# Projections and attention joined into one program per engine, with the first item's maxima behind the last projection chunk

## What was changed

The blocks of `project` and `attend` become one: `project` returns one function per engine, and each engine's program in `attend` calls it first, so that an engine goes on without the end of a block; the semaphore `project_done`, raised when the last stores have landed, holds GpSimd's and ScalarE's attention work. The projections use the same eight PSUM banks as the attention: the token tiles use `mx` and `pv`, the query and key rows `ex`. Item 0's maxima start in `mx` once all token tiles are read; the last chunk's line transposes and the last two `first_rest` come between them. Item 0's operand loads start one chunk earlier (all twelve of the dot kind are issued before the last geo rows of chunk 6); item 1's are split around the transfer of item 0's early maxima, which now goes ahead of three quarters of them. Each operand load of 2n rows becomes two of n rows, without the broadcast source. The gates are made in slots of item 0, the reciprocal in four parts.

```diff
 def load_operands(q, parts, it, to, which=range(2 * LOADS)):
...
-        if side == 0 and not minor:
-            src = parts[kind][0, b, slot + piece, bass.ds(first, n), :].unsqueeze(0).to_broadcast([2, n, T])
-        else:
-            src = parts[kind][side, b, slot:slot + 2, bass.ds(first, n), :]
         row += 0 if minor else 2 * n * piece
-        rows = dst[row:row + 2 * n, :] if kind == GEO else dst[row:row + 2 * n, int(minor), :]
-        q.dma_start(rows, src).then_inc(to[("geo_in", "dot_in")[kind]], 16)
+        for j in range(2):
+
+            from_slot = slot + piece if side == 0 and not minor else slot + j
+            rows = slice(row + j * n, row + (j + 1) * n)
+            to_rows = dst[rows, :] if kind == GEO else dst[rows, int(minor), :]
+            q.dma_start(to_rows, parts[kind][side, b, from_slot, bass.ds(first, n), :])\
+             .then_inc(to[("geo_in", "dot_in")[kind]], 16)
...
@@ project
-        pn = [pb(f"pn{i}", [P, 2, CH]) for i in range(2)]
-        pr = [pb(f"pr{i}", [P, CH]) for i in range(4)]
+        pn = ((mx[:, 0, :], mx[:, 1, :]), (mx[:, 2, :], pv[:, :]))
+        pr = [ex[:, i // 2, (i % 2) * CH:(i % 2 + 1) * CH] for i in range(4)]
...
@@ project, sync
             load_x(NC - 2, 0)
-            stores(NC - 3)
-            load_x(NC - 1, 1)
+            store_v(NC - 3, 0)
+            store_row(NC - 4, 0)
 
             for m in range(NR):
                 q.wait_ge(s_st[m], CPB * 16)
-            for tt in range(TT):
-                q.wait_ge(v_st[tt], CPB * 16)
-
             q.wait_ge(fixed, 2 * FIXES)
+            for tt in range(1, TT):
+                store_v(NC - 3, tt)
+                store_row(NC - 4, tt)
+                if tt % 2:
+                    load(tt // 2)
+            for m in range(4, NR):
+                store_row(NC - 4, m)
+                load(m - 2)
+            load_x(NC - 1, 1)
             for tt in range(TT):
                 store_v(NC - 2, tt)
                 store_row(NC - 3, tt)
-                load_operands(q, parts, 0, sets[0], range(2 * tt, 2 * tt + 2))
+                if tt % 2:
+                    load(4 + tt // 2)
             for m in range(4, NR):
                 store_row(NC - 3, m)
-                load_operands(q, parts, 0, sets[0], range(2 * m, 2 * m + 2))
+                load(2 + m)
             for tt in range(TT):
                 store_v(NC - 1, tt)
                 store_row(NC - 2, tt)
-                load_operands(q, parts, 0, sets[0], range(12 + 2 * tt, 14 + 2 * tt))
+                load(8 + tt)
             for m in range(4, NR):
                 store_row(NC - 2, m)
-                load_operands(q, parts, 0, sets[0], range(12 + 2 * m, 14 + 2 * m))
+            for i in range(LOADS, 2 * LOADS):
+                load(i)
...
             q.dma_start(sets[0]["v"][:, :, :], values[0]).then_inc(sets[0]["v_in"], 16)
             for m in range(NR):
                 store_row(NC - 1, m)
+            load_operands(q, parts, 1, sets[1], range(6))
...
+            q.sem_inc(shared["project_done"], 1)
...
@@ attend, sync
-            load_operands(q, parts, 1, sets[1])
+            rows(0, EARLY, sets[0])
+            load_operands(q, parts, 1, sets[1], range(6, 2 * LOADS))
             q.dma_start(sets[1]["v"][:, :, :], values[1]).then_inc(sets[1]["v_in"], 16)
-            rows(0, EARLY, sets[0])
...
@@ attend, tensor: prologue
+                pe.wait_ge(shared["v_out"], NC * TT)
+                pe.wait_ge(shared["g_out"], NC * TT * 2)
                 for h in range(LEAD, NPV):
                     if MAX_IN[h]:
                         max_tiles_of(-1, static(0), h)
+                    if h == LEAD:
+                        last_lines(NC - 1)
                     if h in TURN:
                         turn(-1, static(0), TURN.index(h))
-
-                        pe.wait_ge(gate_ready, 5)
-                        pe.transpose(pv[0:2 * NC * TT, 0:P], gate[:, :, :].rearrange("p i n -> p (i n)"),
-                                     ident[:, :]).then_inc(gate_turned, 1)
...
@@ attend, vector
             for h in range(LEAD, NPV):
                 if MAX_IN[h]:
                     max_tiles_of(-1, h)
+                if h == LEAD + 1:
+                    for m in range(4, 6):
+                        first_rest(NC - 1, m, False)
                 if h in TURN:
                     turn(-1, TURN.index(h))
-                    gates_()
-                    v.wait_ge(gate_turned, 1)
-                    v.tensor_copy(gts[:, :], pv[0:2 * NC * TT, 0:P]).then_inc(gts_ready, 1)
```

More of the change, by code:

```diff
@@ L64 @@
 LOADS = 12
+LOADED = 2 * LOADS * 16
 VW = 32
@@ L238, in build @@
         fixed = sem("fixed")
-        project(nc, xt, w_qk, b_qk, w_v, w_line, b_v, b_gate, inc, parts, values, sets, fixed,
-                ident, mask_qk, gate_z, wide)
+        shared = {
+            "mp": [sb(f"mp{i}", [P, 2, NKB, NQT]) for i in range(2)], "dull": sb("dull", [P, MX_RING, CH]),
+            "negm": [sb(f"negm{p}", [P, P]) for p in range(2)],
+            "top": [sb(f"top{p}", [P, 2, 2, n]) for p, n in enumerate(PART_BLOCKS)],
+            "high": [sb(f"high{p}", [P, 2, 2, n], BF16) for p, n in enumerate(PART_BLOCKS)],
+            "mrow": [sb(f"mrow{p}", [8 * n, P], BF16) for p, n in enumerate(PART_BLOCKS)],
+            "cleared": sem("cleared"), "wide_ready": sem("wide_ready"), "z_ready": sem("z_ready"),
+            "project_done": sem("project_done"), "v_out": sem("v_out"), "g_out": sem("g_out")}
+        banks = ExitStack()
+        ex = banks.enter_context(nc.psum_tensor("ex", [P, 2, 2 * CH], F32))
+        mx = banks.enter_context(nc.psum_tensor("mx", [P, MX_RING, CH], F32))
+        pv = banks.enter_context(nc.psum_tensor("pv", [P, CH], F32))
+        first = project(nc, sem, xt, w_qk, b_qk, w_v, w_line, b_v, b_gate, inc, parts, values, sets, fixed,
+                        ident, mask_qk, gate_z, wide, shared, ex, mx, pv)
         spare = sets[1]
@@ L260, in build @@
         attend(nc, parts, values, raw, gates, ident, mask_qk, gate_z, wide,
-               out_w, out_b, wg, wu, wd, weights, sets, fixed, rden, x, late)
+               out_w, out_b, wg, wu, wd, weights, sets, fixed, rden, x, late, shared, ex, mx, pv, first)
+        banks.close()
         finish(nc, x, raw, gates, rden, ident, weights, out, late)
@@ L401, with project @@
 FIXES = 4
-def project(nc, xt, w_qk, b_qk, w_v, w_line, b_v, b_gate, inc, parts, values, sets, fixed,
-            ident, mask_qk, gate_z, wide):
+def project(nc, sem, xt, w_qk, b_qk, w_v, w_line, b_v, b_gate, inc, parts, values, sets, fixed,
+            ident, mask_qk, gate_z, wide, shared, ex, mx, pv):
     LN_WRITES = 2
@@ L416, in sb @@
             return ctx.enter_context(nc.sbuf_tensor(name, shape, dt))
[L418 to L422, removed]
         wqk = sb("wqk", [P, NK, 2 * D])
@@ L457, in project @@
         scaled = sem("scaled")
-        v_out = sem("v_out")
-        g_out = sem("g_out")
+        v_out, g_out, cleared, wide_ready = (shared[n] for n in ("v_out", "g_out", "cleared", "wide_ready"))
         v_st = [sem(f"v_st{i}") for i in range(TT)]
@@ L473, in project, with sync @@
         passed = sem("sp_passed1")
-        wide_ready = sem("wide_ready")
         dve = sem("dve")
-        block = ctx.enter_context(nc.Block())
-        @block.sync
-        def _(q):
+        def sync(q):
             q.dma_start(xc[0][:, :, :], xt[0].rearrange("(k p) t -> p k t", p=P)).then_inc(x_in[0], 16)
@@ L526, in _, with load @@
                     stores(c)
+            def load(i):
+                load_operands(q, parts, 0, sets[0], (i,))
             load_x(NC - 2, 0)
-            stores(NC - 3)
-            load_x(NC - 1, 1)
+            store_v(NC - 3, 0)
+            store_row(NC - 4, 0)
             for m in range(NR):
                 q.wait_ge(s_st[m], CPB * 16)
-            for tt in range(TT):
-                q.wait_ge(v_st[tt], CPB * 16)
             q.wait_ge(fixed, 2 * FIXES)
+            for tt in range(1, TT):
[7 more added lines that the diff above has]
+            load_x(NC - 1, 1)
             for tt in range(TT):
@@ L546, in _ @@
                 store_row(NC - 2, tt)
-                load_operands(q, parts, 0, sets[0], range(12 + 2 * tt, 14 + 2 * tt))
+                load(8 + tt)
             for m in range(4, NR):
                 store_row(NC - 2, m)
-                load_operands(q, parts, 0, sets[0], range(12 + 2 * m, 14 + 2 * m))
+            for i in range(LOADS, 2 * LOADS):
+                load(i)
+            for tt in range(TT):
+                q.wait_ge(v_st[tt], CPB * 16)
             q.dma_start(sets[0]["v"][:, :, :], values[0]).then_inc(sets[0]["v_in"], 16)
@@ L557, in _, with gpsimd @@
                 q.wait_ge(s_st[m], NC * 16)
-        @block.gpsimd
-        def _(g):
+            q.sem_inc(shared["project_done"], 1)
+        def gpsimd(g):
             g.memset(ident[:, :], 0.0).then_inc(id_ready, 1)
@@ L570, in _ @@
             for i in range(2):
```

(91 more changed lines are left out.)

## The computation

```python
# shapes: x (2, 2048, 256); 16 heads of 16; hidden size of the last block 768
qkv = (x @ qkv_w + qkv_b) -> q, k, v                      # per head
std_logits = einsum('bhqd,bhkd->bhqk', q, k) * dh ** -0.5
w1, w2 = x_prev @ w1_write, x @ w2_write                  # x_prev: x one token earlier
r1, r2 = x @ w1_read, x @ w2_read                         # 4 numbers a head
write_lines, read_lines = exterior(w1, w2), exterior(r1, r2)   # 6 numbers a head, unit length
geo_logits = einsum('bqhi,bkhi->bhqk', read_lines, write_lines @ J6) * inc_scale
std_attn, geo_attn = causal softmax of each
std_out, geo_out = std_attn @ v, geo_attn @ (x @ geo_w + geo_b)
gate = mean over heads of sigmoid(x @ gate_w + gate_b)
a = ((1 - gate) * std_out + gate * geo_out) @ out_w + out_b
x = layernorm(x + a)
x = layernorm(x + down(silu(gate_proj(x)) * up(x)))
```

## Where the time went without the edit

| | |
|---|---|
| median of 3 runs | 1713.91 us (1712.94 to 1715.13) |
| profiled execution, its own time | 1713.8 us |
| its span | 1712.1 us |
| granted TensorE clock, mean | 0.967 |
| PE busy | 1597.8 us (93%) |
| DVE busy | 1073.9 us (63%) |
| ACT busy | 1196.7 us (70%) |
| POOL busy | 334.2 us (20%) |

### Its profile

One profiled execution on the slowest core, in us unless ns is written; L12 is line 12 of the kernel. 1 busy time (PEld: TensorE's weight loads), 2 busy tenths in 40 slices (PEclk: granted clock), 3 DMA queues, 4 the chain that ended last, 5 costly groups with the idle time before them and its releaser, 6 DMA issues. The chain is left out here.

```text
span 1712.1 us, 31671 instructions
## 1 busy us (share of the span) xinstructions
PE 1597.8 (93%) x11809; PEld 560.2 (33%) x11809; DVE 1073.9 (63%) x2580; ACT 1196.7 (70%) x1409; POOL 334.2 (20%) x479
## 2 busy tenths in 40 slices
PE   8997269999999999999999999999999989999997
PEld 4554112222222222222222222222222235555564
DVE  4885386766677676776777667677676335544433
ACT  2442208999999999999998999999999951211211
POOL 4442311212121121211211112111121323211000
PEclk9998658999999999999999999999999999999999
DMA  5884521321212212122121221212213023222000
GB/s 172 249 252 154 184 73 42 89 90 50 89 51 69 73 50 72 50 69 73 49 83 52 69 73 50 73 49 69 74 54 114 22 82 132 74 74 86 12 13 25
DMA packets 95579, 140.31 MB, mean 82 GB/s; under 512 B 6352, under 2 KB 64528, under 8 KB 93360
## 3 DMA queue, kind: packets, MB, share of 16 engines
q1 hardware_dynamic: 94208, 135.08, 23.9%
q0 software_dynamic: 624, 2.75, 0.6%
q10 hardware_dynamic: 576, 0.28, 0.1%
HBM read 81.96 MB, written 55.61 MB: 80 GB/s over the span
## 5 line engine op out<-in xcount | busy, mean ns | idle before, releaser
L1234 ACT ACTIVATE prob<-ex 128x1024 f32<-128x1024 f32 (+1 forms) x1152 | 1055.4, 976 | 127.6 <-PE ex L1053 110.6
L1253 DVE TENSOR_REDUCE mp<-mx 128x1 f32<-128x512 f32 x768 | 493.1, 685 | 201.9 <-PE mx L1091 201.8
L1148 PE MATMUL pv<-prob,va 128*32 128x512 f32 (+3 forms) x5120 | 588.4, 541 | 1.7 <-POOL prob L1021 0.4
L1021 POOL TENSOR_SCALAR_AFFINE_SELECT prob<-prob 128x256 f32<-128x256 f32 (+1 forms) x384 | 185.4, 483 | 966.5 <-ACT prob L1234 961.5
L1059 PE MATMUL ex<-dq,dk 34*128 34x512 bf16 (+7 forms) x2560 | 335.8, 348 | 7.9 <-ACT prob L1234 2.2
L1250 DVE CUSTOM_DVE_ANT_0 dull<-mx,mask_qk 128x128 f32<-128x128 f32 (+3 forms) x512 | 223.2, 488 | 98.4 <-PE mx L1091 98.2
L1091 PE MATMUL mx<-dk,dq 64*128 64x512 bf16 (+3 forms) x1280 | 227.6, 357 | 17.9 <-issue 10.4
L1053 PE MATMUL ex<-gq,gk 38*128 38x512 bf16 (+3 forms) x1280 | 218.9, 355 | 10.0 <-DMA dq<-mrow 8.7
L1053 PEld LDWEIGHTS ex<-gq,gk 38*128 38x128 bf16 x1280 | 56.5, 93 | 417.7 <-ACT prob L1234 363.4
L1148 PEld LDWEIGHTS pv<-prob,va 128*32 128x32 f32 x5120 | 108.5, 108 | 232.8 <-issue 186.6
L1577 ACT ACTIVATE sg<-pg 128x512 f32<-128x512 f32 x48 | 28.7, 597 | 219.4 <-PE pg L1517 219.1
(11 more groups left out here) (108 smaller groups left out, 906.7 us busy)
## 6 DMA issues: line engine op xcount, KB each, us to landing
values<-vn SPq DMA_DIRECT2D x32, 512.0 KB, 5.2
va<-values SPq DMA_DIRECT2D x16, 1024.0 KB, 18.6
raw<-on SPq DMA_DIRECT2D x64, 256.0 KB
parts_dot<-sp SPq DMA_DIRECT2D x32, 384.0 KB, 5.4
dq<-parts_dot SPq DMA_DIRECT2D x96, 128.0 KB
dk<-parts_dot SPq DMA_DIRECT2D x96, 128.0 KB
parts_geo<-sp SPq DMA_DIRECT2D x16, 288.0 KB, 5.4
gq<-parts_geo SPq DMA_DIRECT2D x96, 48.0 KB
```

Of the source, the lines that this page charges most:

```text
L1021: g.affine_select(out=cut, in_=cut, compare_op=ALU.is_ge, fill=0.0, base=0, pattern=[[0, nb], [1, P]], channel_multiplier=-1).then_inc(mas ...
L1148: last = pe.matmul(pv[blk * VW:(blk + 1) * VW, CH - w:CH], sets[which]["v"][:, kb, blk * VW:(blk + 1) * VW], prob[UNIT_AT[s, j, kind] % NP ...
L1234: act.activation(prob[n % NPROB][:, :].rearrange("p (b c) -> p b c", b=2)[:, :, 0:w], ex[:, n % 2, :].rearrange("p (b c) -> p b c", b=2)[: ...
L1253: return v.tensor_reduce(out=to, in_=source, axis=AX.X, op=ALU.max)
```

## On the chip

Faster: a run takes 3.1% less time than it did.

| | before | after |
|---|---|---|
| median | 1714.52 us | 1661.38 us (4 runs, 1661.14 to 1662.08) |
| ratio to the kernel before | | 0.9693 (95% interval 0.9678 to 0.9707) |
| span of the profiled execution | 1712.1 us | 1659.4 us |
| granted TensorE clock, mean | 0.967 | 0.981 |

What follows compares the result with a forecast made beforehand. No engine was full where the change acts; the last chunk waited for DMA. First scores 41 us earlier, 1 us given back in item 0, then TensorE-bound attention unchanged: 1674 us, range 1664 to 1690.

Steps and rivals of the forecast that it cites:

- three steps: Up to item 0's first scores: transposes near 181 us, maxima right behind, then about 8 us; first scores near 218, not 259.
- how much of the stall would go: Last chunk: half of ScalarE's 35.4 us of store waits goes, line transposes near 181 us instead of 199 (18 us).
- Maxima under the tail: After the last line transposes: maxima no longer wait 12 us for the block's end; they take 27 us plus some 2.
- From the turn to the first scores: Before item 0's attention: 20.4 us becomes about 8, without the gates and with the maxima's transfer ahead of the loads.
- 1 us back in item 0: Item 0's attention: gates use idle VectorE time, but its loads come later, costing 1 us.
- the way to a slower kernel: Attention: doubled SyncE issues delay each item's stores and maxima by 3 us, 16 items lose 48: 1721 us; slower 0.03.

## Looking back

### Why the forecast had the direction and the cause, but too small a gain

The forecast was 1674 us, in a range of 1664 to 1690; the changed kernel takes 1661.4 instead of 1714.5. It summed three steps up to the first attention scores of item 0 and expected these at 218 us; they come at 206.35, where before it was 259.07.

**The main cause.** The operand loads had an outermost dimension of 2, and so ran on about two of sixteen DMA engines, in front of the stores of the last chunks. That is shown by two kernels which differ from the one before only in how each load is cut in two. Cut by rows, so that the outermost dimension becomes n (16 or 6), the kernel took 1683.2 us against 1715.2: 32 of the 53 us. Cut by columns, with the dimension of 2 left, it took 1721.3 us against 1715.0. In the kernel before, a stretch with nothing but these loads (220 to 240 us) shows it without any run:

```profile
q1 hardware_dynamic: 340, 1.31, 12.8%
```

This is the line of its DMA queue from 215 to 240 us: packets, MB, share of 16 engines. 12.8% is 2.05 engines, at some 52 GB/s, steady, for loads with a broadcast source and without. The Trainium skill, in "DMA: Bandwidth & Descriptors", section "Why a DMA increments its semaphore by 16 and not by 1", says that a transfer runs on the largest number of engines up to 16 that divides the slowest dimension of both its access patterns; by that rule these loads get two. The 12.8% agree.

**The step that missed: how much of the stall would go.** The forecast let half of ScalarE's 35.4 us of waits for stores go, and put the last chunk's line transposes at 181 us. Of the 35.4 us, 27.2 went (8.2 are left), and the transposes moved from 198.99 to 172.12: 26.9 us instead of 18. Those 8.9 us are most of the 11.7 us by which the first scores were forecast too late. No row gave the half. Cutting the loads by rows alone, without the earlier start, took away 19.8 us of the wait (15.6 left) and brought the transposes to 177.38, 21.6 us earlier: more than the 18 us that were forecast for form and order together. The order came on top: the changed kernel with the old order of the loads still had 15.8 us of waits and its transposes at 177.56, so 5.4 us of the 26.9 are the new order. The shares depend on what is changed first: the joined program with the new order but the old loads had the transposes at 186.42, 12.6 us earlier than before, and took 1696.9 us. What the 8.2 us that are left wait behind was not looked into.

**Maxima under the tail: right.** From the transposes to the turn 29 us were forecast, 28.57 measured, 39.68 before. VectorE sets this stretch: it still takes its reduces one after another, now from 172.54 us. With the maxima held until six loads of item 1 had been issued and the stores had landed, and the last two subtractions put ahead of them, the kernel took 1676.4 us, 15.0 more; because of those loads that is an upper bound. Against the kernel before with its loads cut by rows (41.0 us from the transposes to the turn) the overlap is worth 12.4 us.

**From the turn to the first scores: right in kind, 2.3 us short.** Forecast 8 us, measured 5.66, before 20.40. The forecast put the transfer's landing behind ten maxima tiles of 0.6 us; TensorE works on such tiles from 201.09 us and goes over to the scores at 206.35 with no wait for the transfer, so the landing was hidden. Of the 14.7 us gained, 9.2 came from the form of the loads: cut by rows alone, the stretch is 11.2 us although the maxima's transfer stood behind item 1's loads, as their last issue (209.4 us) was 10 us before the transfer's (219.3). So with loads of n rows, putting the transfer ahead of them, to which the forecast gave part of the gain, was not needed there; no run tried it in the joined program. The remaining 5.5 are the gates: before, VectorE spent 239.39 to 245.01 us on them,

```profile
239.39 0.41 DVE L1358 TENSOR_SCALAR gate_z<-gate_z 128x512 f32<-128x512 f32 x1
239.84 3.35 DVE L1360 RECIPROCAL gate_z<-gate_z 128x512 f32<-128x512 f32 x1
...
244.73 0.28 DVE L1374 COPY gts<-pv 64x128 f32<-64x128 f32 x1 [0.52 <-PE pv L1205]
```

between the turn and the last maxima. No run put the gates back alone; that share is read from this row and the two stretches.

**The end.** The forecast gave 1 us back in item 0 and named, as the way to a slower kernel, twice as many issues on SyncE. Neither shows: the span is 52.7 us shorter, and the first scores come 52.7 us earlier. With the 11.7 us of the steps, that 1 us makes the 12.6 by which the forecast was too slow. A dot load now costs SyncE about 0.45 us of issue for 64 KB; before, one of 128 KB cost 0.6 us with the queue free and up to 3.9 us with the two engines backed up.

The three steps together, 26.9 + 11.1 + 14.7 = 52.7 us; by cause, from the runs and on the way to the first scores: 29.5 us the form of the loads (first scores at 229.61 instead of 259.07), then 5.3 the order, 12.4 the overlap, 5.5 the gates. This is the split with the form changed first.

### What to carry to other kernels

Divide a stretch's DMA share by 1/16: here a steady 0.13 with transfers waiting in the queue came to two engines' work, and the transfers had an outermost dimension of 2. They also delayed the stores behind them, so the price showed as another engine's wait for a store. Before forecasting how much of such a wait goes, change the one thing held to be its cause in the old kernel and measure: here the form alone took 19.8 of 35.4 us, and form and order together 27.2. Change the form of the loads before their order: here the form alone was worth 32 us, and the new order and joined program with the old form only 18.

### What the runs showed of the hardware beyond that

In the kernel before, cutting every operand load (128 or 48 KB) by columns into two with 2 KB runs cost 6.3 us in all (1721.3 against 1715.0), while cutting each by rows into two, as many issues, gained 32.

A slow load can hurt late: with the old form of the loads in the changed kernel, the first scores were 15.8 us later than in the changed kernel, but the whole took 35.6 us more. Two later transfers of maxima, in pieces of 6 KB or less and issued behind such loads, were waited for 8.92 and 6.87 us, some 50 and 90 us after the first scores, and the granted clock from 300 to 400 us was 0.95 instead of 1.00.
